# Transposing the early tile's probabilities on VectorE in 32x32 blocks instead of on TensorE

## What was changed

In all groups but the last, TensorE no longer transposes the early tile. VectorE does it after `probs_low` of the late tile: sixteen transposes of a 32x32 block, each for all four heads at once (32 partitions x 128 elements), which together write the same PSUM bank in the same layout. The last group keeps TensorE's transposes. The one semaphore for both tiles' transposes becomes two. ScalarE's and GpSimd's instruction orders stay as they were.

```diff
+BLOCK = 32
...
+        pt_ready = {PT_EARLY: sem("pt_early_ready"), PT_LATE: sem("pt_late_ready")}
...
-                mm.then_inc(pt_ready, 1)
+                mm.then_inc(pt_ready[i], 1)
...
                 for u in range(UNITS):
                     project(g + 1, u)
-                for i in TP_ORDER:
-                    transpose_probs(g, i)
+                transpose_probs(g, PT_LATE)
...
             def probs_high(g, i):
-                act.wait_ge(pt_ready, parts_done(g, i))
+                act.wait_ge(pt_ready[i], g + 1)
...
+            def transpose_early(g):
+
+                dve.wait_ge(probs_done, 2 * g + EARLY + 1)
+                dst, src = pt_source(PT_EARLY), s_early[:]
+                for a in range(0, P, BLOCK):
+                    for b in range(0, P, BLOCK):
+                        last = nc.vector.transpose(dst[b:b + BLOCK, :, a:a + BLOCK], src[a:a + BLOCK, :, b:b + BLOCK])
+                last.then_inc(pt_ready[PT_EARLY], 1)
...
-                for i in TP_ORDER:
-                    probs_low(g, i)
+                probs_low(g, PT_LATE)
+                if nxt:
+                    transpose_early(g)
+                probs_low(g, PT_EARLY)
```

More of the change, by code:

```diff
@@ L194, in block_kernel @@
         rsums_done, probs_done = sem("rsums_done"), sem("probs_done")
-        pt_ready, pt_hi_done, pt_lo_done = sem("pt_ready"), sem("pt_hi_done"), sem("pt_lo_done")
+        pt_hi_done, pt_lo_done = sem("pt_hi_done"), sem("pt_lo_done")
+        pt_ready = {PT_EARLY: sem("pt_early_ready"), PT_LATE: sem("pt_late_ready")}
         at_ready, at_hi_done, at_lo_done = sem("at_ready"), sem("at_hi_done"), sem("at_lo_done")
```

## The program it belongs to

```python
q = rope((x @ wq).reshape(B, S, N_Q_HEADS, HEAD_DIM), pos)
k = rope((x @ wk).reshape(B, S, N_KV_HEADS, HEAD_DIM), pos)
v = (x @ wv).reshape(B, S, N_KV_HEADS, HEAD_DIM)
qg = q.reshape(B, S, N_KV_HEADS, G, HEAD_DIM)
scores = jnp.einsum('bqhgd,bshd->bhgqs', qg, k) * sm_scale
allowed = (j <= i) & (j > i - SLIDING_WINDOW)
attn = softmax(jnp.where(allowed, scores, neg), axis=-1)
out = jnp.einsum('bhgqs,bshd->bqhgd', attn, v).reshape(B, S, N_Q_HEADS * HEAD_DIM)
return out @ wo
# block: x + attention(layernorm(x)) + ffn(layernorm(x))
```

## The kernel as it stood

| | |
|---|---|
| time, median of 3 runs | 233.2 us (232.9 to 235.58) |
| profiled execution, its own time | 234.78 us |
| its span, slowest core | 232.9 us (cores 231.0 to 232.9) |
| TensorE busy | 224.6 us (96%) |
| VectorE busy | 154.4 us (66%) |
| ScalarE busy | 138.8 us (60%) |
| GpSimd busy | 137.8 us (59%) |

### Its profile

The page is one execution under the profiler, slowest core; times in us unless marked ns, Lnnn a source line. Parts: engine busy times, 40 slices in busy tenths (PEclk is TensorE's granted clock), DMA queues, the critical chain, the costliest instruction groups (busy, mean ns, idle before and its releaser), DMA issues.

```text
span 232.9 us, 3862 instructions; the slowest of 8 cores (231.0 to 232.9 us)
## 1 busy us (share of the span) xinstructions
PE 224.6 (96%) x1359; PEld 202.5 (87%) x1359; DVE 154.4 (66%) x387; ACT 138.8 (60%) x303; POOL 137.8 (59%) x90
## 2 busy tenths in 40 slices
PE   7899899999999999999999999999999999999695
PEld 2697799999999998998999899899989989988485
DVE  3667776765439794985579187557918857957832
ACT  2569677776586566755476374547637657349320
POOL 1306000000198869997886978788697969569510
PEclk9988888888888888888888888888889999999889
DMA  5999998997487932820760382067027100000002
GB/s 134 306 328 335 344 324 269 256 262 240 157 223 205 264 121 70 269 69 1 220 185 3 72 266 73 0 218 187 3 58 250 55 1 1 3 0 0 0 0 90
DMA packets 6358, 34.13 MB, mean 147 GB/s; under 512 B 704, under 2 KB 1472, under 8 KB 3264
## 3 DMA queue, kind: packets, MB, share of 16 engines
q1 hardware_dynamic: 6336, 33.83, 47.9%
HBM read 33.31 MB, written 0.52 MB: 145 GB/s over the span
## 4 chain that ended last, share of the span: by engine, by line
PE 91%; DVE 3%; ACT 2%; DMA 1%; issue 1%; POOL 0%; DVEq 0%; ACTq 0%
PE bank L474 27%; PE bank L349 24%; PE bank L570 18%; PE bank L409 7%; PE bank L540 4%; PE bank L526 3%; PE bank L518 3%; PE bank L542 2%; PE bank L548 2%; DMA acc<-x 1%; DVE s_late L915 1%; PE bank L550 1%; ACT wo_hi L671 1%; ACT s_late L706 1%; DVE stats L934 1%
## 5 line engine op out<-in xcount | busy, mean ns | idle before, releaser
L1055 POOL TENSOR_TENSOR qk_lo<-raw,qk_hi 128x1024 fp32r<-128x1024 f32 (+1 forms) x21 | 42.6, 2044 | 40.5 <-ACT qk_hi L671 40.4
L349 PE MATMUL bank<-xt_hi,gu_hi 128*128 128x256 f32 x112 | 30.3, 306 | 1.0 <-DVE flags L804 1.0
L349 PE MATMUL bank<-xt_lo,gu_hi 128*128 128x256 f32 x112 | 30.2, 305 | 0.0
L474 PE MATMUL bank<-xt_hi,qk_hi 128*128 128x256 f32 x160 | 27.9, 301 | 0.0
L474 PE MATMUL bank<-xt_hi,qk_lo 128*128 128x256 f32 x160 | 27.4, 298 | 0.0
L474 PE MATMUL bank<-xt_lo,qk_hi 128*128 128x256 f32 x160 | 27.2, 296 | 0.0
L927 DVE TENSOR_TENSOR at_lo<-bank,at_hi 128x512 fp32r<-128x512 f32 x16 | 11.0, 689 | 24.2 <-ACT at_hi L716 24.2
L349 PEld LDWEIGHTS bank<-xt_hi,gu_hi 128*128 128x128 f32 x112 | 24.7, 221 | 1.4 <-issue 1.1
L349 PEld LDWEIGHTS bank<-xt_lo,gu_hi 128*128 128x128 f32 x112 | 24.7, 221 | 0.3
L474 PEld LDWEIGHTS bank<-xt_hi,qk_hi 128*128 128x128 f32 x160 | 23.8, 210 | 0.5 <-issue 0.4
L1055 POOL TENSOR_TENSOR wo_lo<-raw,wo_hi 128x1024 fp32r<-128x1024 f32 x10 | 24.1, 2437 | 0.0
(11 more groups left out here) (154 smaller groups left out, 580.9 us busy)
## 6 DMA issues: line engine op xcount, KB each, us to landing
raw<-qk SPq DMA_DIRECT2D x7, 1280.0 KB, 6.6
raw<-wo SPq DMA_DIRECT2D x8, 1024.0 KB, 6.3
raw<-gate_up SPq DMA_DIRECT2D x7, 1024.0 KB, 13.1
raw<-down SPq DMA_DIRECT2D x7, 512.0 KB, 14.1
raw<-wv SPq DMA_DIRECT2D x2, 1024.0 KB, 8.1
raw<-qk SPq DMA_DIRECT2D x2, 512.0 KB, 7.3
acc<-x SPq DMA_DIRECT2D x2, 256.0 KB, 3.5
out<-acc SPq DMA_DIRECT2D x4, 128.0 KB, 1.7
```

The source lines that it names most:

```text
L349: mm = nc.tensor.matmul(dst, w, m, start=first and n == 0, stop=last and n == len(passes) - 1)
L474: mm = nc.tensor.matmul(unit_bank(u)[:, h, :], w[:, tile, kb * P:(kb + 1) * P], x_part[:, kb, :], start=(n, kb) == (0, 0), stop=(n, kb) == ...
L1055: nc.gpsimd.tensor_tensor(lo[:, tiles, :], raw[:, slot_of((kind, n)), tiles, :], f32(hi[:, tiles, :]), ALU.subtract).then_inc(w_lo_done[ki ...
```

## On the chip

Run time went up by 15.0%.

The kernel became slower: 271.77 us (median of 10 runs) against 234.62 us of the kernel before in the same runs, a ratio of 1.150 (95% interval 1.139 to 1.160). The prediction was 240 us, 232 to 250.

A forecast was written before the change was run, and what follows sets the result against it. TensorE was taken to bound the attention groups. Per group, 1.5 us of added wait and slipped work less 0.5 us of transposes gave some 1.0 us, 7 us in seven groups: slower, 240 us, range 232 to 250.

The forecast's parts named there:

- TensorE bounds the groups, and that VectorE's share says little: Attention groups: TensorE busy 20.00 of 20.00 us; VectorE has room by share (13.52 of 20 us), but the place matters.
- 3.7 us would go from TensorE: Early half of eight transposes leaves TensorE, 0.53 us a group, 3.7 us in seven groups.
- a block takes about 0.2 us: VectorE's sixteen added transposes of 128 elements: about 0.2 us each, 3.2 us together, estimated from two 256-element instructions.
- The prediction's own sum: At the attend, VectorE's blocks then ScalarE's copy and the early subtraction make TensorE wait about 1.0 us longer each group.
- pauses might raise the granted clock: TensorE's clock rises from 0.81, the wait vanishes and most of the 3.7 us stays gained: 231 us; no chance given.
- the way to the other side: Case for a gain: blocks overlap to 0.13 us each, or pauses raise TensorE's clock: 231 us; no chance given.
- a late ScalarE costs 0.5 us more a group: ScalarE stands at the early copy; its later copies and VectorE's next masks slip: 0.5 us more a group allowed.
- about 18 us would be lost at 0.3 us a block: If each of VectorE's sixteen blocks takes 0.3 us, the loss is nearer 18 us; no chance given.

## Afterwards

### Why the prediction was wrong in its size

**Main cause.** The move put VectorE's sixteen block transposes into the loop that sets the length of a group, and they took 5.36 us a group there, 0.335 us each. TensorE saved 0.53 us a group and waited 3.18 us for them; then it ran at a granted clock of 0.50 to 0.57 in the attend step behind each wait (the product of probabilities and values). In a group that took 20.38 us before and 24.75 us after, the attend step became 1.59 us longer, 1.2 us of it by the low clock. With one block in place of sixteen, a steady group took 17.6 to 17.7 us and cores at a clock of 0.98 to 0.99 took 216 to 222 us. With all sixteen a group took 24.0 to 26.9 us on cores at about 0.84, and still 23.6 to 23.9 us on a core at 0.96 with idle matmuls in the wait; no core in any run with all sixteen took less than 252 us.

**That TensorE bounds the groups, and that VectorE's share says little: right.** VectorE was busy for 13.5 of 20 us, so 5.4 us fit by share. But it reaches the blocks only after both query rotations and the late subtraction, when TensorE has just 3 us of other work left before it needs the result (163.33 to 166.28 us in the trace after).

**That 3.7 us would go from TensorE: right as a term.** 0.53 us of transposes left each of seven groups. As a gain it did not show even with one block alone. A steady group then took 17.7 us, as before at the same clock: the transposes were 0.43 us shorter, and the attend step was 0.4 us longer, since VectorE's early subtraction came late even so. And the second group's interval was 4.4 us over a steady one, since ScalarE's early copy now waits for VectorE in the first group, which the prediction had not seen.

**That a block takes about 0.2 us: wrong, and the first failed step.** The estimate took two instructions of 256 elements that start 0.34 us apart and scaled the gap to 128 elements. Those two overlap: the first lasts 0.42 us. The transposes do not: one lasts 0.32 us and the next starts 0.335 us after it. The same elements in four instructions of 512 took 2.92 us, 0.73 us each; from these two sizes an instruction costs 0.20 us and an element 1.03 ns. Sixteen fixed parts make 3.2 of the 5.36 us. The Trainium skill, "VectorE: DVE Perf Modes", section "The DRAIN you can't avoid", says that the next operation does not start until the pipe has emptied, save one that is not held, and its section "Rules for kernel authors" asks for few operations. The trace of the transposes agrees, 0.335 us from start to start for 0.32 us of work; the two that the estimate was scaled from start 0.34 us apart for 0.42 us of work, so the second did not wait for the first to end. The prediction's own sum, with 0.135 us more for each of sixteen, gives 1.0 + 2.2 = 3.2 us of waiting, and 3.18 us was measured: the place of the wait and its start were right, the term was mis-sized.

**That pauses might raise the granted clock: wrong, they lowered it, and this is the second failed step.** It was part of the way to the other side, and the sum put the clock behind a wait at no cost. In the 6 us behind a wait the clock was 0.51, against 0.81 before the change in work that followed without a pause. With eleven idle matmuls in the wait it stayed at 0.81 on two cores, where TensorE came to the attend step as late as without them; a group took 23.44 us there in place of 24.75 us. So the low clock cost 1.3 us in that group. With the sixteen blocks' elements in four instructions, at a clock near 1.00, four of seven shorter waits on one core had no low clock behind them, so not each pause brings it. The Trainium skill, "TensorE: Matmul & The Clock Gate", section "What's actually happening", says that the throttled state is the default and that activity releases it; the run with the filled wait agrees, 0.81 against 0.51.

**That a late ScalarE costs 0.5 us more a group: not shown.** With ScalarE's early copy put last, its wait there fell from 8.1 to 3.9 us and steady groups took 23.7 to 24.3 us. In the old order, with idle matmuls in TensorE's wait, they took 23.6 to 23.9 us on a core at a like clock, and two cores of the reordered kernel at 0.82 and 0.84 took 266.5 and 264.0 us, as cores of the changed kernel do there. In the group of 24.75 us TensorE's wait, its attend step, its scores and the transposes gone make up the whole difference, and nothing is left for such a term.

**That about 18 us would be lost at 0.3 us a block: too little too.** At 0.335 us the prediction's sum gives 3.2 us a group, 22 us in seven. The seven groups grew by 38.3 us. Worked out from the rows, 22.4 us of it is TensorE's waits, less 3.7 us of transposes; 2.8 us is the attend step, 0.4 us longer behind a wait with the clock kept at 0.81 too; 5.0 us is the last two groups, which had a higher clock before (18.1 and 17.7 us, against 20.4 us at 0.81) and lost it; the rest, about 12 us, is the low clock behind the waits.

### What to carry to other kernels

Work moved to an engine with idle time is priced at its place in that engine's order: follow the moved work from what releases it to what waits for it, round the loop, before its share is looked at. Price many small instructions by how far apart equal small instructions of that kind start, and expect a fixed part that does not shrink with the size (here 0.20 of 0.335 us). Where TensorE gets a new pause, add what the clock may cost behind it (here 1.3 us in the group followed through, for a pause of 3.2 us), not the pause alone.

### What the runs showed of the hardware that was not expected

- A pause of 2.1 us behind idle matmuls, and one of 3.2 us by itself, were followed by matmuls 0.43 us apart for 512 columns, at a granted clock of 0.50 to 0.58, although the engine was busy again at once. Of seven pauses of 1.9 to 2.8 us on a core that was else near 1.00, three had this behind them and four had not; which of them do stays open.
- The changed kernel's groups hardly follow the granted clock, 24.0 to 26.9 us on cores at about 0.84 and 23.6 to 23.9 us on one at 0.96 with eleven idle matmuls in the wait, while those of the kernel before take 20.4 us at 0.81 and 17.7 us at 1.00. So the loss is larger where the clock is high, about 6 us a group in place of 4.4.
